# Graph perceptron of each node tile moved from a stage of its own into the gather stage, with earlier loads and splits of the expert weights

**Trace summary.** One profiled execution on the slowest core, in us unless ns is written; L12 is line 12 of the kernel. 1 busy time (PEld: TensorE's weight loads), 2 busy tenths in 40 slices (PEclk: granted clock), 3 DMA queues, 4 the chain that ended last, 5 costly groups with the idle time before them and its releaser, 6 DMA issues.

```text
span 943.2 us, 16006 instructions
## 1 busy us (share of the span) xinstructions
PE 778.6 (83%) x4976; PEld 708.0 (75%) x4977; DVE 555.8 (59%) x1383; ACT 204.3 (22%) x552; POOL 547.7 (58%) x591
## 2 busy tenths in 40 slices
PE   3699998898998998998899999930699999999800
PEld 2589988788998988888888977820578888888800
DVE  6646656355555565645456245379757777677645
ACT  3611111001111111111111122110233333433300
POOL 1377777777777777777777612064046666566300
PEclk9989999569998999999899999765599999999955
DMA  8664444333333333333333345600012222222166
GB/s 251 195 188 137 127 127 117 105 103 106 102 105 103 105 104 103 108 101 106 101 107 102 89 141 189 184 28 0 11 57 67 72 72 71 74 67 72 51 218 200
DMA packets 62645, 102.99 MB, mean 109 GB/s; under 512 B 14857, under 2 KB 43486, under 8 KB 62467
## 3 DMA queue, kind: packets, MB, share of 16 engines
q0 software_dynamic: 24192, 66.09, 24.0%
q1 hardware_dynamic: 34833, 32.44, 11.2%
q10 hardware_dynamic: 3570, 3.80, 1.2%
HBM read 85.21 MB, written 17.09 MB: 108 GB/s over the span
## 4 chain that ended last, share of the span: by engine, by line
POOL 34%; issue 19%; DVE 18%; PE 17%; DMA 6%; DVEq 3%; ACT 1%; ACTq 0%; SPq 0%; POOLq 0%
POOL e_w L377 34%; DVE aggT_parts L1202 4%; DVE aggT L1226 3%; PE bank L390 3%; PE bank L885 2%; PE bank L463 2%; PE bank L1077 2%; DVE aggT L1216 2%; DMA e_w<-xn_rows,c_src 2%; PE bank L872 1%; DVEq L173 1%; PE bank L855 1%; DMA aggT<-expert_results 1%; DVE aggT_parts L1205 1%; DVE aggT L1275 1%
## 5 line engine op out<-in xcount | busy, mean ns | idle before, releaser
L377 POOL DMA_INDIRECT e_w<-xn_rows,c_src x392 | 380.5, 971 | 152.5 <-issue 117.6
L390 PE MATMUL bank<-spare,e_w 128*128 128x64 f32 x1568 | 208.3, 286 | 39.4 <-DMA e_w<-xn_rows,c_src 39.0
L390 PEld LDWEIGHTS bank<-spare,e_w 128*128 128x128 f32 x1568 | 203.5, 204 | 48.7 <-DMA e_w<-xn_rows,c_src 42.0
L509 DVE TENSOR_TENSOR aggT<-aggT,bank 128x128 f32 x98 | 27.9, 285 | 149.6 <-PE bank L390 146.8
L1077 PE MATMUL bank<-xT_parts,aggT_parts 128*128 x224 | 84.4, 387 | 6.7 <-DVE aggT_parts L1205 4.3
L1122 POOL DMA_INDIRECT expert_results<-aggT,to_idx x56 | 58.0, 1036 | 47.3 <-DVE aggT L1216 37.7
L1188 ACT ACTIVATE aggT<-bank,e_b 128x128 f32<-128x128 f32 x224 | 61.0, 384 | 96.2 <-PE bank L1156 96.1
L1107 POOL DMA_INDIRECT aggT<-xn_rows,from_idx x56 | 60.5, 1080 | 31.3 <-POOL from_idx L1103 22.8
L1077 PE MATMUL bank<-mix_w_parts,aggT_parts 128*128 x224 | 73.7, 340 | 0.0
L463 PE MATMUL bank<-xT,mix_w 128*128 128x128 f32 x400 | 70.6, 305 | 0.0
L463 PE MATMUL bank<-e_b,mix_w 128*128 128x128 f32 x400 | 68.6, 299 | 0.0
(11 more groups left out here) (215 smaller groups left out, 1363.0 us busy)
## 6 DMA issues: line engine op xcount, KB each, us to landing
e_w<-xn_rows,c_src POOLq DMA_INDIRECT x392, 2.8
aggT<-expert_results SPq DMA_DIRECT2D x12, 512.0 KB, 5.7
e_w<-in_L_ffn_W SPq DMA_DIRECT2D x4, 1024.0 KB, 7.5
q_w<-in_L_ffn_W SPq DMA_DIRECT2D x4, 1024.0 KB, 8.0
xn_rows<-e_w SPq DMA_DIRECT2D x5, 640.0 KB, 3.3
q_w<-xn_rows SPq DMA_DIRECT2D x25, 128.0 KB, 2.4
xn_rows<-spare SPq DMA_DIRECT2D x5, 640.0 KB, 4.2
out<-aggT ACTq DMA_DIRECT2D x6, 512.0 KB, 4.2
```

The costliest lines, as they stand in the source:

```text
L377: pool.indirect_dma_start(out=ring[c % RING], out_offset=None, in_=xn_rows[:, :], in_offset=bass.IndirectOffsetOnAxis(ap=c_src[:, c:c + 1] ...
L390: ins = pe.matmul(win(g)[:, m * WIN:(m + 1) * WIN], ring[s][:, m * P:(m + 1) * P], onehot[:, g % HOTS, j, :], start=(j == 0 and m == 0), s ...
```

**Timings so far.**

| | before |
|---|---|
| median of 3 runs | 942.76 us |
| profiled execution | 944.96 us |
| its span in the trace | 943.2 us |
| mean granted TensorE clock | 0.88 |
| TensorE busy (of the span) | 83% |
| VectorE busy | 59% |
| GpSimd busy | 58% |
| ScalarE busy | 22% |

**Reference program.**

```python
def gnn(x, src, dst, w, eps, w1, b1, w2, b2):          # the graph perceptron
    agg = segment_sum(w[:, None] * x[src], dst, 3125)
    h = (1.0 + eps[0]) * x + agg
    return relu(h @ w1 + b1) @ w2 + b2
def mix(x, Wq, Wk, Wv, Wm, W1, W2, g1, b1, g2, b2):    # 8 heads
    Q, K, v = elu(x @ Wq) + 1, elu(x @ Wk) + 1, x @ Wv
    msg = layernorm(heads(Q, K, v) @ Wm) * g1 + b1
    return x + layernorm(relu(concat(x, msg) @ W1) @ W2) * g2 + b2
def ffn(x):                                            # top 2 of 8 experts
    probs = softmax(x @ gate_w + gate_b)
    return sum(p_e * (gelu(x @ W1[e] + b1[e]) @ W2[e] + b2[e]) for e in top2(probs))
xn = layernorm(x)
x = x + gnn(xn, ...) + mix(xn, ...)
x = x + ffn(layernorm(x))
```

**Change tried.** The perceptron of node tile t is computed inside the gather stage: its first product follows group 4(t + 2), that is 4096 edges behind, ScalarE applies the bias and the relu, the second product follows one group later, and VectorE adds it to the tile's row one group after that, followed by the row's moments (`bn_stats`). The sums of `aggT` are complete by then if no group's first destination lies too far behind; a flag computed in the prologue tells this, the added term is multiplied by it, and a fallback recomputes the perceptron for other edge orders. The waits on gathered rows are per group of four instead of per two. The expert weights are loaded into buffers as they come free towards the end of the gather stage; the rounded parts are taken by ScalarE, the first three rests by GpSimd, the other four by VectorE. The chunk loop is replaced by a stage with one norm over all 25 tiles, its application shared by ScalarE and VectorE, then transposes and logits tile by tile.

```diff
+    READY = 2 * CH
+    def mlp_bank(t):
+        return bank[7] if t < 5 else bank[1] if t == NT - 1 else bank[6]
+    def g1T(t):
+        return halves(eb2[:, 6 * D:7 * D] if t < 5 else eb2[:, 4 * D:5 * D] if t == NT - 1 else eb2[:, 3 * D:4 * D])
...
+        dve.tensor_reduce(far[:, 1:2], ahead[:, :], AX.X, ALU.max)
+        dve_link(dve, dve.tensor_scalar(far[:, 2:3], far[:, 0:1], float(WIN), None, ALU.is_ge))
+        dve_link(dve, dve.tensor_scalar(far[:, 3:4], far[:, 1:2], 0.0, None, ALU.is_gt))
+        dve_link(dve, dve.tensor_tensor(far[:, 0:1], far[:, 2:3], far[:, 3:4], ALU.max))
+        dve.tensor_copy(flag[:, :], far[:, 0:1])
+        dve.tensor_scalar(far[:, 1:2], far[:, 0:1], -1.0, 1.0, ALU.mult, ALU.add).then_inc(S["flag_ready"], 1)
...
-            if j % 2 == 0:
-                pe.wait_ge(gath_done[s // 2], 32 * (c // RING + 1))
+            if j == 0:
+                pe.wait_ge(gath_done[s // CH], 16 * CH * (c // RING + 1))
...
+        if g >= READY and g % CH == 0:
+            pe_g1(pe, g // CH - 2)
+        if g > READY and g % CH == 1:
+            pe_g2(pe, g // CH - 2)
+    def pe_g1(pe, t):
+        if t == 0:
+            pe.wait_ge(S["rest_loaded"], REST)
+            pe.wait_ge(S["sorted_ready"], 1)
+        pe.wait_ge(S["win_added"], min(t * CH + READY, GROUPS))
+        if 0 < t < NT - 1:
+            pe.wait_ge(S["g2_done"], t)
+        for m in range(KH):
+            for k in range(KH):
+                ins = pe.matmul(mlp_bank(t)[:, m * P:(m + 1) * P], g_w1[:, k, m * P:(m + 1) * P], aggT[:, k, t * P:(t + 1) * P], start=(k == 0), stop=(k == KH - 1))
+        ins.then_inc(S["g1_ready"], 1)
+    def pe_g2(pe, t):
+        pe.wait_ge(S["g1T_ready"], t + 1)
+        for k in range(KH):
+            ins = pe.matmul(mlp_bank(t)[:, D:2 * D], g1T(t)[:, k, :], g_w2[:, k, :], start=(k == 0), stop=(k == KH - 1))
+        ins.then_inc(S["g2_ready"], 1)
...
+            for g in here[2:]:
+                pe_group(pe, g)
             if i < NT:
+                if i >= 2:
+                    pe.wait_ge(S["mzT_ready"], i - 1)
                 for m in range(KH):
                     ins = pe.matmul(ps_nd[:, m * P:(m + 1) * P], ks_bd[:, m, :], qT[:, m, i * P:(i + 1) * P], start=True, stop=True)
                 ins.then_inc(S["den_sum"], 1)
-            for g in here[2:]:
-                pe_group(pe, g)
+        pe_g1(pe, NT - 2)
+        pe_g1(pe, NT - 1)
+        pe_g2(pe, NT - 2)
+        pe_g2(pe, NT - 1)
...
+            if g >= READY and g % CH == 0:
+                dve.wait_ge(S["g1_ready"], g // CH - 1)
...
+            if g > READY and g % CH == 2:
+                add_g2(g // CH - 2)
         row = lambda t: xres[:, t, :]
+        terms = [0] * NT
+        def arrived(t, done, count):
+            terms[t] += 1
+            if terms[t] == 2:
+                dve.wait_ge(S[done], count)
+                return dve.bn_stats(stats[:, t, :], row(t))
+        def add_g2(t):
+            dve.wait_ge(S["g2_ready"], t + 1)
+            dve.scalar_tensor_tensor(out=row(t), in0=mlp_bank(t)[:, D:2 * D], scalar=sorted_[:, 0:1], in1=row(t), op0=ALU.mult, op1=ALU.add).then_inc(S["g2_done"], 1)
+            return arrived(t, "g2_done", t + 1)
...
+        def relu(t):
+            act.wait_ge(S["g1_ready"], t + 1)
+            for m in range(KH):
+                ins = act.activation(g1T(t)[:, m, :], mlp_bank(t)[:, m * P:(m + 1) * P], ACT.Relu, bias=g_b1[:, m:m + 1])
+            ins.then_inc(S["g1T_ready"], 1)
+        def relu_after(g):
+            if g == READY:
+                act.wait_ge(S["rest_loaded"], REST)
+            if g >= READY and g % CH == 0:
+                relu(g // CH - 2)
...
-    splits = [(e_w1[:, 0, :], top_w1[0], low_w1[0]), (e_w2[:, 0, :], top_w2[0], low_w2[0]), (e_w1[:, 1, :], top_w1[1], low_w1[1]),
-              (e_w2[:, 2, :], top_w2[2], low_w2[2]), (e_w2[:, 1, :], top_w2[1], low_w2[1])]
-    EARLY_TOPS, EARLY_LOWS = 3, 2
...
+    half = NE * HE // 2
+    W1_PIECES = [(k, slice(h * half, (h + 1) * half)) for k, h in ((1, 0), (0, 1), (1, 1), (0, 0))]
+    part_w1 = lambda k, s: (e_w1[:, k, s], top_w1[k][:, s], low_w1[k][:, s])
+    part_w2 = lambda c: (e_w2[:, c, :], top_w2[c], low_w2[c])
+    splits = [part_w1(*W1_PIECES[0]), part_w1(*W1_PIECES[1]), part_w1(*W1_PIECES[2]), part_w2(0), part_w1(*W1_PIECES[3]), part_w2(1), part_w2(2)]
+    POOL_LOWS = 3
...
-        dve.tensor_copy(top.bitcast(F32R), whole).then_inc(S["top_taken"], 1)
-    def take_low(pool, n):
+        act.wait_ge(whole_loaded[n], 16)
+        act.activation(top.bitcast(F32R), whole, ACT.Copy).then_inc(S["top_taken"], 1)
+    def take_low(eng, n):
         whole, top, low = splits[n]
-        pool.wait_ge(S["top_taken"], n + 1)
-        pool.sem_inc(S["pool_past"], 1)
-        pool.tensor_tensor(low.bitcast(F32R), whole, top, ALU.subtract).then_inc(S["low_taken"], 1)
+        eng.wait_ge(S["top_taken"], n + 1)
+        eng.tensor_tensor(low.bitcast(F32R), whole, top, ALU.subtract).then_inc(S["low_taken"], 1)
...
+    def sp_norm(sp):
+        def load_w1(n, groups):
+            k, s = W1_PIECES[n]
+            sp.wait_ge(S["win_ready"], groups)
+            sp.dma_start(e_w1[:, k, s].rearrange("p (e n) -> p e n", n=HE),
+                         a["L0_ffn_W1"][s.start // HE:s.stop // HE, k * P:(k + 1) * P, :].rearrange("e p n -> p e n"), allow_slow_non_contiguous=True).then_inc(w1_loaded[n], 16)
+        def load_w2(c):
+            sp.dma_start(e_w2[:, c, :].rearrange("p (e n) -> p e n", e=NE), a["L0_ffn_W2"][:, c * P:(c + 1) * P, :].rearrange("e p n -> p e n"),
+                         allow_slow_non_contiguous=True).then_inc(w2_loaded[c], 16)
+        sp.dma_start(e_b1[:, :], a["L0_ffn_b1"].rearrange("e (c p) -> p (e c)", p=P), allow_slow_non_contiguous=True).then_inc(b1_loaded, 16)
+        sp.wait_ge(S["mT_ready"], NE * D // P)
+        load_w2(0)
+        load_w1(1, GROUPS - 6)
+        load_w1(0, GROUPS - 4)
+        sp.wait_ge(S["mT_ready"], NT)
+        load_w2(1)
+        load_w2(2)
+        sp.wait_ge(S["m_ready"], NT)
+        load_w2(3)
+        load_w1(2, GROUPS - 2)
+        load_w1(3, GROUPS)
         sp.wait_ge(S["agg_ready"], 1)
+        sp.dma_start(e_b2[:, :], a["L0_ffn_b2"].rearrange("e n -> (e n)").partition_broadcast(P), allow_slow_non_contiguous=True).then_inc(b2_loaded, 16)
         for c in range(CHUNKS):
-            for n, (to, frm) in enumerate(pieces[c * share:(c + 1) * share], c * share):
-                sp.dma_start(to, frm, allow_slow_non_contiguous=True).then_inc(experts_loaded[n], 16)
-            sp.wait_ge(S["n2_ready"], (c + 1) * NB)
-            sp.dma_start(xn2_rows[c * NB_TOK:(c + 1) * NB_TOK, :].rearrange("(j p) d -> p j d", p=P), xn2[:, :, :]).then_inc(S["n2_stored"], 16)
-        sp.wait_ge(S["n2_stored"], 16 * CHUNKS)
-        for loaded in experts_loaded:
-            sp.wait_ge(loaded, 16)
-    def dve_mlp(dve):
-        dve.sem_inc(S["g2_done"], 4)
-        row = lambda t: xres[:, ds(t, 1), :].rearrange("p a d -> p (a d)")
-        def moments(t, j):
-            dve.wait_ge(S["g2_done"], t + 5)
-            dve.sem_inc(S["dve_past"], 1)
-            return dve.bn_stats(stats5[:, j, :], row(t))
-        def step(i):
-            if not isinstance(i, int) or i > 0:
-                dve.wait_ge(S["logit_ready"], i)
-                dve.sem_inc(S["dve_past"], 1)
-                dve.tensor_tensor(logits[:, ds((i - 1) * NB, NB), :], bank[7][:, 0:NB * NE].rearrange("p (j e) -> p j e", e=NE),
-                                  gate_b[:, :].unsqueeze(1).to_broadcast([P, NB, NE]), ALU.add).then_inc(S["logits_done"], 1)
-            if isinstance(i, int) and i == CHUNKS:
-                return
-            for j in range(NB):
-                t = i * NB + j
-                dve.wait_ge(S["g2_ready"], t + 1)
-                dve.sem_inc(S["dve_past"], 1)
-                dve.tensor_tensor(row(t), row(t), bank[4 + j % 4][:, 0:D], ALU.add).then_inc(S["g2_done"], 1)
-                if j:
-                    moments(t - 1, j - 1)
-            dve_link(dve, moments(t, j))
-            dve.sem_inc(S["dve_past"], 1)
-            for j in range(NB):
-                ins = dve.bn_aggr(mv5[:, j, :], stats5[:, j, :])
-            ins.then_inc(S["var5"], 1)
-            dve.wait_ge(S["std5"], i + 1)
-            dve_link(dve, dve.reciprocal(rstd5[:, :], std5[:, :]))
-            if not isinstance(i, int) or i > 0:
-                dve.wait_ge(S["n2_T"], i * len(pairs))
-                dve.wait_ge(S["n2_stored"], i * 16)
-            for j in range(NB):
-                dve.tensor_scalar(xn2[:, j, :], row(i * NB + j), mv5[:, j, 0:1], rstd5[:, j:j + 1], ALU.subtract, ALU.mult).then_inc(S["n2_ready"], 1)
-            dve.wait_ge(S["n2_ready"], i * NB + NB)
-        step(0)
-        for n in range(2):
-            dve.wait_ge(experts_loaded[n], 16)
-        take_top(dve, 0)
-        with dve.Fori(1, CHUNKS) as i:
-            dve_steps.enter(i - 1, 2)
-            step(i)
```

(169 more changed lines are left out.)

157 lines of the change are left out of this document (87 added, 70 removed).

**Outcome.** Change in run time: -3.4%.

| | before | after |
|---|---|---|
| median | 944.3 us (4 runs) | 909.02 us (4 runs, 907.04 to 912.07) |
| ratio | 1 | 0.966, 95% interval 0.962 to 0.970 |
| profiled execution, span | 944.96, 943.2 us | 912.07, 910.3 us |
| last window product ends | 544.5 us | 552.3 us |
| router starts (first maximum over the logits) | 625.6 us | 605.3 us |

By stages of the two profiled executions: the gather stage ends 7.8 us later, the stage behind it lasts 53.0 instead of 81.1 us (28.1 less), the router up to the first expert transposes 44.5 instead of 55.5 us (11.0 less), and the rest 1.6 us less; together 32.9 us.

The account below looks back on a forecast made before the run. GpSimd's issue was taken to bound the gather stage, with TensorE taking over after the change; 942.8 + 10 (stretch) - 30 (stage behind the gathers) - 9 (router) = 914 us, range 895 to 936.

Parts of the forecast that it names:

- TensorE taking over as the bound of the whole gather stage: Gather stage: added products need 5.9 us per 50 us where 3.9 us are idle, so TensorE replaces GpSimd as bound.
- 10 us of stretch: Gather stage: lengthening taken into the sum, between some 17 us lacking over 425 us and most regained by a higher clock.
- The new products: Gather stage: six float32 matmuls added per tile, 2.4 us of TensorE a tile, one tile every 20.4 us.
- the rising clock as a way out: Gather stage: closed gaps might raise TensorE's clock from 0.93 towards 1.0 and give most of some 17 us back.
- the way to lose that it named: TensorE's clock stays low: 60 us of products added nearly whole, norm stage gives back only 40, about 960 us; slower: 0.07.
- The stage behind the gathers: Norm, transposes and logits after the gathers: shrinks from 80 us to an estimated 50 us, 30 us less.
- two tiles: Stage behind the gathers: the perceptron of the last two tiles remains there, about 6 us.
- the root and what lies around it: Stage behind the gathers: moments and root behind ScalarE's weight copies, about 10 us.
- the norm: Stage behind the gathers: the norm shared by two engines, 6 us.
- transposes and logits: Stage behind the gathers: 25 tiles at about 1 us, held up a little by weight copies, 28 us.
- The router: Moving GpSimd's weight rests ahead frees about 13 us, less some 4 us for rests VectorE takes: 9 us less.

**Why the prediction was right in its sum and wrong in one step.**

Measured were 909.0 us against 914 predicted; by stages 7.8 us more, 28.1 less, 11.0 less and, in the stages behind, 1.6 less, where the prediction had 10 more, 30 less and 9 less.

**Main cause.** The perceptron's products were moved into time that TensorE had anyway. With the perceptron put back alone behind the gathers the kernel took 964.7 us, 55.6 us more than the changed kernel's 909.0 and 2.4% more than the kernel before; with the perceptron left out altogether it took 900.8 us. So inside the gather stage the whole perceptron costs 8.2 us. The traces show where its time came from: between 120 and 545 us TensorE waited 41.4 us for gathered rows without the perceptron and 20.9 us with it, and TensorE's products of the windows and of the attention steps took 408.4 us without it and 391.6 us with it. About 5 of the 8.2 us are the last two tiles, which no gather covers: from the last window product to the root of the second norm 11.3 us pass with the perceptron (545.8 to 557.1 us, in the run that only gave four subtractions of weights back to GpSimd and has the same gather stage) and 6.4 us without it (545.3 to 551.6). The rest may lie in the gathers, which took 496.9 to 500.4 us from first issue to last in the three traces with the perceptron among them and 495.5 and 495.6 us in the two without (498.6 before the change); that is not shown.

**The step that failed: TensorE taking over as the bound of the whole gather stage.** The prediction counted 5.9 us of new products in each 50 us against 3.9 us of idle time, let all other work of TensorE stand as it was, and took 10 us of stretch. The new products cost what it said: those of 23 tiles took 54.2 us, 2.36 us a tile against 2.4. It was the other work that shrank. The products of the windows and of the attention steps, the same number in each kernel, took 423.1 us before, where the granted clock was 0.93 between 220 and 470 us; 408.4 us with the change but no perceptron, at 0.97; and 391.6 us with the perceptron, at 1.00. Among them, the attention's 200 products of 128x128 took 70.6, 64.4 and 63.2 us in these three, the 100 of 128x256 51.1, 51.4 and 47.4. Between 220 and 470 us TensorE was busy for 238.1 us after the change, against 228.1 us before, with the products of twelve more tiles in them. GpSimd stayed the bound of most of the stage (it idles 117.6 us for its own issue in both kernels, 1.5 us for TensorE), and TensorE still waited 20.9 us for gathered rows between 120 and 545 us. The prediction named the rising clock as a way out, but did not take it as the likelier case; the way to lose that it named, a clock that stays low, did not come. Busy time counted at a lowered clock overstated the load here.

Not all of the rise is the perceptron's, and what in the rest of the change lifted the clock from 0.93 to 0.97 was not tried. The sum of idle time is not the answer: TensorE idled 24.7 us of these 250 without the perceptron and 21.9 us before. Its longest pause was shorter, 1.86 us against 2.39; that this is the cause is not shown. The Trainium skill, "TensorE: Matmul & The Clock Gate", section "The HAM clock gate", says that "the default state is throttled, and activity releases the throttle". Two of the traces agree, 0.93 with 22 us of idle time in these 250 us before and 1.00 with 12 us after; the 0.97 with 25 us without the perceptron does not follow from the idle time alone.

**The 7.8 us by which the stage ended later have three other sources, so the 10 us came near them by luck.** In the last 30 to 35 us of the stage, behind the rows of the 93rd of the 98 groups, the chain that ended last is TensorE's own in both kernels, but for 0.6 us of ScalarE, and only there does the predicted step hold. In the profiled execution these rows started TensorE 2.6 us later (517.40 against 514.79 us; GpSimd issued their last gather 2.1 us later). The perceptron's products in this chain took 1.81, 0.92 and 0.95 us, 3.7 us. And the group that had waited took 2.73 us instead of 1.10: TensorE now waits for the rows of a whole group, not of half a group, so that all of its products stand behind the wait. These three account for the 7.8 us. The clock fell there in both kernels, after pauses of 1.9 us now and 2.3 us before, and the 16 products (32 records) behind it took 5.20 and 5.25 us, where later ones took 3.63.

In two other traces with the perceptron among the gathers the clock did not fall there and the last gather was issued 2.3 and 4.2 us earlier: with all weights loaded behind the last group the stage ended at 545.0 us, and with only four subtractions of weights given back to GpSimd in the router at 545.8 us, against 544.5 before the change. So the stage ended 7.8, 0.5 and 1.2 us later in the three, and the median of the changed kernel (909.0) lies 3 us under its profiled execution (912.1). Whether the early loads delay the stage's end stays open: beside a load that gather took 4.46 us to land and 2.79 us without one, but 4.05 us in the kernel before, with no load running; in the run that ended at 545.8 us the chain goes through a later gather that took 6.08 us to land, while the DMA moved 350 to 365 GB/s. What decides whether the clock falls there stays open.

**The stage behind the gathers: 53.0 us where 50 were predicted, from 81.1.** The terms hold in the main: 4.3 us for two tiles (6 predicted); 11.1 us for the root and what lies around it (10), of which 7.2 us are ScalarE's four weight copies (1.8 us each); 8.4 us for the norm (6); and 25 tiles of transposes and logits at 1.17 us, 29.3 us (28). This last part is TensorE's own time at a clock of 0.50. Some of the rest is GpSimd's doing: an operation of VectorE on 128x25 elements took 3.13 us beside a subtraction of weights and ended 0.05 us behind it, where a reciprocal of the same shape took 0.32 us, and the longest of VectorE's twelve normalisations took 4.41 us beside the next subtraction, where their median is 0.40. Both stand in the chain that ended last, an estimated 2.8 and 4.0 us by these rows; moving those subtractions was not tried.

**The router: 11.0 us less where 9 were predicted.** Three short operations of VectorE had lasted 6.38, 4.28 and 4.11 us beside GpSimd's subtractions of weights; now they take 0.38, 0.58 and 0.17 us. Two weight copies of VectorE, 2.4 us of the chain before, are also gone from the router, and the prediction had no term for them. The cause is shown: with the last four subtractions given back to GpSimd at the start of the router, and VectorE freed of them, the kernel took 917.9 us, 8.9 us more, and VectorE's operations with two operands in SBUF ended 0.2 us behind GpSimd's instruction each time, four times. The Trainium skill, "SBUF — State Buffer", section "Who interferes with whom", calls the ports that the two share an exclusive lock, held for the whole instruction and taken also by a `tensor_tensor` with both inputs in SBUF; the trace agrees, as reductions with one input kept their 0.36 us beside the same subtractions.

**What brought nothing.** Loading the expert weights early: with all loads behind the last group one execution took 907.3 us, within the runs of the changed kernel (907.0 to 912.1). Rewriting the norm stage is no gain by itself: without the overlap the rest of the change came out at 964.7 us, and an estimated 949 us if the 16 us that this order of work waited for VectorE's additions are taken off; the old stage had the norm of one chunk beside the perceptron of the next.

**What to carry to other kernels.**

Work for TensorE went nearly free into a stage that another engine's issue rate sets, though the profile showed TensorE 91% busy there. Where the granted clock in such a stage is below 1.00, part of the busy time is the clock and can come back: here the same products took 423.1 us at 0.93 and 391.6 us at 1.00. The price is paid at the end of such a stage, where TensorE's own work is the chain: there the added products cost their full time, 3.7 us here, and a late transfer is not caught up. Short operations of VectorE that last for many times their usual duration are worth a look at what GpSimd runs at that moment; VectorE doing a subtraction of 128x2048 itself (2.3 us) was cheaper in the router than waiting for GpSimd to do it (4.5 us).

**What was not expected of the hardware.**

An idle time of 1.9 us on TensorE was followed by half the clock for some 7 us in one execution, one of 2.3 us in the kernel before by a fall too, and one of 1.7 us in the same place by no fall in another. A gather of 128 rows took 4.46 us to land beside a 1 MB load, with 320 GB/s moved, and 2.79 us at the same place without the load, but 4.05 us in the kernel before, also without one. Without the perceptron TensorE idled more than before the change (24.7 against 21.9 us of 250) and yet had the higher clock, 0.97 against 0.93.
